# Second attention: the maxima are turned by VectorE and placed by four transfers, and the loops are written out

### What is the reference?

```python
q = _conv1x1(Wq, query).reshape(B_, H, D, Lq)
k = _conv1x1(Wk, context)
v = _conv1x1(Wv, context)
...
attn = jnp.einsum('bhdi,bhdj->bhij', q, k) * scale
attn = jax.nn.softmax(attn, axis=-1)
out = jnp.einsum('bhij,bhdj->bhdi', attn, v).reshape(B_, Cq, Lq)
return _conv1x1(Wo, out) + bo[None, :, None] + query
```

### What does the change do?

Maxima: each S product now takes every fourth query (`q:L:KT`) and not 128 neighbours. `mx` gets 32 columns for each of the four products, of which four are filled. One VectorE transpose turns it in squares of 32 by 32, and because of the stride each head's 512 maxima then lie as four runs of 128 neighbours on four partitions. Four transfers, one for each head, put them into the stack. The sign moves to the fixed row (-1.0 for 1.0). M is now behind the last S of its unit, and S run 12 steps ahead. The PE transposes, the identity matrix, the copy `mrow` and M's place in the ring are gone.

Loops: the hardware loops of all three stages are written out, and waits have constants for register values. GpSimd splits the first inputs ahead of its memsets.

```diff
-            with eng.Fori(1, TURNS - 1) as t:
+            for t in range(1, TURNS - 1):
...
-    AHEAD = 10
+    AHEAD = 12
...
-        mrow = sb("mrow", [HPG, L], F32R)
-        mx = sb("mx", [P, 2, KT, HPG])
-        ident = sb("ident", [P, P])
+        mx = sb("mx", [P, 2, KT, ROWS])
+        mxT = sb("mxT", [P, 2, ROWS, KT])
...
+                if s < UNITS:
+                    out += [("S", s, part)]
+                    out += [("M", s, 0)] * (part == NST - 1)
...
-                if i == 9 and lu + 1 < units:
-                    out += [("M", lu + 1, 0)]
...
-                        mm = pe.matmul(psum[:, bank + x % 2, :], QKS[rows, slot, pair, q * P:(q + 1) * P],
+                    mm = pe.matmul(psum[:, bank + x % 2, :], QKS[rows, slot, pair, q:L:KT],
...
-                        bank = ring_bank(t, c)
-                        for q in range(KT):
-                            mm = pe.transpose(psum[0:HPG, bank, q * P:(q + 1) * P], mx[:, v % 2, q, :],
-                                              ident[:, :])
-                        mm.then_inc(ring_filled, 1)
...
-                        act.activation(mrow[:, :], psum[0:HPG, c.piece % ST_BANKS, :], ACT.Copy,
-                                       scale=-1.0).then_inc(ring_done, 1)
...
+            dve.memset(mx[:, :, :, :], 0.0).then_inc(mx_filled, 1)
...
-                dve.memset(QKS[:, slot, :, L:2 * L].bitcast(F32), 1.0).then_inc(fixed_rows, 1)
+                dve.memset(QKS[:, slot, :, L:2 * L].bitcast(F32), -1.0).then_inc(fixed_rows, 1)
...
+                if kind == "M":
+                    dve.wait_ge(gen_released, end)
+                    if v >= 2:
+                        dve.wait_ge(max_loaded, 16 * HPG * (v - 1))
+                    dve.transpose(mxT[:, v % 2, :, :].rearrange("p r t -> p t r"), mx[:, v % 2, :, :]).then_inc(turned, 1)
...
-                        for a in range(2):
-                            row = HALF * a + STACKED
-                            sp.dma_start(QKS[row:row + 1, v % RING, :, 0:L].bitcast(F32),
-                                         mrow[2 * (1 - a):2 * (1 - a) + 2, :].bitcast(F32)).then_inc(max_loaded, 16)
...
+                    sp.wait_ge(turned, v + 1)
+                    for head in range(HPG):
+                        a, pair = 1 - head // PAIRS, head % PAIRS
+                        row = HALF * a + STACKED
+                        sp.dma_start(QKS[row:row + 1, v % RING, pair, 0:L].bitcast(F32),
+                                     mxT[head:P:ROWS, v % 2, :, :]).then_inc(max_loaded, 16)
```

More of the change, by code:

```diff
@@ L705, in walk @@
             stage_of(0, pair_stages(True, False))
-            with eng.Fori(1, PAIRS - 1) as t:
+            for t in range(1, PAIRS - 1):
                 stage_of(t, pair_stages(False, False))
@@ L956, in attention1 @@
     OBANK = 7
-    AHEAD = 10
+    AHEAD = 12
+    STACK = 16 * 3 * 2
     with ExitStack() as ctx:
@@ L1041, in attention1 @@
         PROLOGUE += [("S", 1, i) for i in range(AHEAD)]
[L1043 to L1050, removed]
-            for i in range(NST):
[L1052 to L1061, removed]
-                if i in (7, 11, 15):
[L1063 to L1068, removed]
@@ new lines, in step @@
+        def step(u):
+            g, b, even = u % GROUPS, u // GROUPS, u % 2 == 0
+            out = [("RL", b - 1, 0)] * (g == 0 and b > 0)
+            for i in range(NST):
+                out += [("ST", u, i)]
+                s, part = u + 1 + (i + AHEAD) // NST, (i + AHEAD) % NST
+                if s < UNITS:
+                    out += [("S", s, part)]
+                    out += [("M", s, 0)] * (part == NST - 1)
+                if i == 2 and even and u + 3 < UNITS:
+                    out += [("STACK", u // 2 + 1, 1)]
+                if i == 3 and u > 0:
+                    out += [("AV", u - 1, KT - 1)]
+                if i == 4 and even and u >= 4:
+                    out += [("OC", u // 2 - 2, 0)]
+                if i in (7, 11, 15):
+                    out += [("AV", u, i // HPG - 1)]
+                if i == 5 and even and u + 4 < UNITS:
+                    out += [("Q", u // 2 + 2, 0)]
+                if i == 13 and even and u + 4 < UNITS:
+                    out += [("K", u // 2 + 2, 0), ("SPLIT", u // 2 + 2, 0)]
+                if i in (5, 13) and g == 1 and b + 1 < B:
@@ L1069, in step @@
                     out += [("V", b + 1, i // 8)]
-                if i in (5, 13) and g == 3 and not (first and b == 0):
+                if i in (5, 13) and g == 3 and b > 0:
                     out += [("OUT", b - 1, i // 8)]
-                if i == 8 and g == 1 and not last:
+                if i == 8 and g == 1 and b + 2 < B:
                     out += [("XL", b + 2, 0)]
-                if i == 8 and g == 3 and not last:
+                if i == 8 and g == 3 and b + 2 < B:
                     out += [("X", b + 2, 0), ("X", b + 2, 1)]
-                if i == 9 and lu + 1 < units:
-                    out += [("M", lu + 1, 0)]
@@ L1078, in step @@
-                if i == 9 and even:
-                    out += [("R", lu // 2 - 1, 0)] * before
+                if i == 9 and even and u >= 2:
+                    out += [("R", u // 2 - 1, 0)]
                 if i == 10 and not even:
[L1081 to L1084, removed]
-            return out
@@ L1087, in after @@
[L1087 to L1094, removed]
+                    out += [("STACK", (u + 3) // 2, 0)] * (u + 3 < UNITS)
+                    out += [("OH", u // 2 - 1, 0)] * (u >= 3)
+                if i == 15 and even and u >= 2:
+                    out += [("SC", u // 2 - 1, 0)]
@@ L1095, in counted @@
+            return out
+        LAST = UNITS // 2 - 1
+        TAIL = [("AV", UNITS - 1, KT - 1), ("OC", LAST - 1, 0), ("R", LAST, 0), ("RL", B - 1, 0),
+                ("SC", LAST, 0), ("OH", LAST, 0), ("OC", LAST, 0), ("OUT", B - 1, 0), ("OUT", B - 1, 1)]
+        def counted(stages):
+            out, ends, c = [], {}, Marks(0, 0)
             for kind, v, x in stages:
@@ L1100, in counted @@
                     end = ends.get((2 * v + x - RING, NST - 1))
+                if kind == "M":
+                    end = ends[v]
                 out.append((kind, v, x, c, end))
-                c = after(kind, x, c)
+                gen = kind in ("V", "OUT") or (kind == "S" and x % 2 == 1)
+                c = Marks(c.use + gen, c.piece + (kind in ("ST", "Q", "K")))
                 if kind == "ST":
                     ends[v, x] = c.piece
[L1105 to L1131, removed]
+                if kind == "S":
+                    ends[v] = c.use
+            return out
+        WALK = counted(PROLOGUE + [s for u in range(UNITS) for s in step(u)] + TAIL)
         block = ctx.enter_context(nc.Block())
@@ L1240, in _, with ring_bank @@
-            pe.sem_inc(av_done, KT)
-            walk(pe, stages)
+            def ring_bank(c):
+                if c.piece >= ST_BANKS:
+                    pe.wait_ge(ring_done, c.piece - ST_BANKS + 1)
+                return c.piece % ST_BANKS
+            for kind, v, x, c, end in WALK:
+                if kind in ("Q", "K", "V") and x == 0:
+                    b = v if kind == "V" else v // 2
+                    pe.wait_ge(x_lo, 2 * b + (1 if kind == "Q" else 2))
+                    if v == 0:
+                        pe.wait_ge(w_lo, "QKV".index(kind) + 1)
+                if kind in ("Q", "K"):
+                    m = 0 if kind == "Q" else 1
+                    cs = slice((v % 2) * P, (v % 2 + 1) * P)
+                    bank = ring_bank(c)
+                    for ct in range(CT):
+                        mm = split_product(pe, psum[:, bank, :], W_hi[:, m, ct, cs], W_lo[:, m, ct, cs],
+                                           X_hi[:, m, ct, :], X_lo[:, m, ct, :], ct == 0, ct == CT - 1)
+                    mm.then_inc(ring_filled, 1)
+                if kind == "V":
+                    bank = claim(c)
+                    for k in range(2):
+                        ks = slice((2 * x + k) * P, (2 * x + k + 1) * P)
+                        for ct in range(CT):
+                            mm = split_product(pe, psum[:, bank, k * C:(k + 1) * C],
+                                               X_hi[:, 1, ct, ks], X_lo[:, 1, ct, ks],
+                                               W_hi[:, 2, ct, :], W_lo[:, 2, ct, :], ct == 0, ct == CT - 1)
+                    mm.then_inc(gen_filled, 1)
+                if kind == "S":
+                    slot, q, pair, a = v % RING, x // HPG, x // 2 % PAIRS, 1 - x % 2
+                    if x == 0:
+                        pe.wait_ge(stack_loaded[slot], (v // RING + 1) * STACK)
+                    bank = claim(c) if x % 2 == 0 else GEN[c.use % len(GEN)]
+                    rows = slice(a * HALF, a * HALF + STACKED)
+                    mm = pe.matmul(psum[:, bank + x % 2, :], QKS[rows, slot, pair, q:L:KT],
+                                   QKS[rows, slot, pair, L:2 * L], start=True, stop=True)
```

(217 more changed lines are left out.)

206 lines of the change are left out of this document (6 added, 200 removed).

### What did one profiled run look like?

The page is one execution under the profiler, slowest core; times in us unless marked ns, Lnnn a source line. Parts: engine busy times, 40 slices in busy tenths (PEclk is TensorE's granted clock), DMA queues, the critical chain, the costliest instruction groups (busy, mean ns, idle before and its releaser), DMA issues. The chain is left out here.

```text
span 1563.3 us, 22857 instructions
## 1 busy us (share of the span) xinstructions
PE 1362.4 (87%) x7712; PEld 895.3 (57%) x7712; DVE 914.2 (58%) x1144; ACT 649.8 (42%) x1174; POOL 583.6 (37%) x576
## 2 busy tenths in 40 slices
PE   5898989989898984399999999957999998999993
PEld 3676766657676752287888888843444443444331
DVE  5487878787787866313232321146867767767750
ACT  3233333333333322234232322213766766766671
POOL 3143434333443424154100001043456646647533
PEclk9899999999999976599999999976999999999986
DMA  5433433333333320440202001027464564564521
GB/s 187 105 90 91 112 93 91 103 102 99 103 95 89 86 65 14 143 142 32 81 1 81 0 4 51 1 90 126 72 122 112 103 119 111 98 122 88 99 64 55
DMA packets 71473, 134.53 MB, mean 86 GB/s; under 512 B 17944, under 2 KB 23456, under 8 KB 71376
## 3 DMA queue, kind: packets, MB, share of 16 engines
q1 hardware_dynamic: 62864, 123.15, 32.7%
q0 software_dynamic: 8224, 9.52, 2.2%
q10 hardware_dynamic: 288, 0.59, 0.1%
HBM read 56.65 MB, written 13.21 MB: 45 GB/s over the span
## 5 line engine op out<-in xcount | busy, mean ns | idle before, releaser
L1298 DVE TENSOR_REDUCE a_mx<-ps 128x2 f32<-128x1024 f32 x256 | 309.0, 1223 | 118.1 <-PE ps L1196 118.1
L1260 ACT ACTIVATE a_PT<-ps 128x512 f32<-128x512 f32 x512 | 272.8, 595 | 109.7 <-PE ps L1216 105.6
L245 POOL TENSOR_TENSOR a_PT<-a_PT 128x256 f32<-128x256 f32 (+1 forms) x128 | 148.8, 1191 | 296.9 <-PE ps L353 296.9
L1216 PE MATMUL ps<-a_QKS 49*128 49x512 f32 x512 | 199.4, 465 | 18.7 <-ACT a_PT L1260 12.0
L1196 PE MATMUL ps<-a_QKS 48*128 48x512 f32 x512 | 197.3, 484 | 18.0 <-DMA a_QKS<-a_srcM 13.1
L842 DVE TENSOR_TENSOR m_g_lo<-m_g,m_g_hi 128x512 fp32r<-128x512 f32 x64 | 46.8, 732 | 266.2 <-ACT m_g_hi L788 265.6
L1216 PEld LDWEIGHTS ps<-a_QKS 49*128 49x128 f32 x512 | 83.6, 190 | 178.7 <-ACT a_PT L1260 132.9
L449 DVE TENSOR_REDUCE a_mx<-ps 128x1 f32<-128x512 f32 x256 | 163.3, 680 | 33.1 <-PE ps L306 32.9
L405 ACT ACTIVATE a_PT<-ps 128x512 f32<-128x512 f32 x256 | 137.8, 594 | 77.8 <-PE ps L333 76.0
L1226 PE MATMUL ps<-a_PT,a_V 128*32 128x512 f32 x1024 | 139.9, 619 | 0.2 <-ACT a_PT L1260 0.2
L784 ACT ACTIVATE m_g<-ps,m_b_col 128x512 f32<-128x512 f32 x64 | 44.1, 689 | 223.5 <-PE ps L36 223.5
(11 more groups left out here) (139 smaller groups left out, 2617.3 us busy)
## 6 DMA issues: line engine op xcount, KB each, us to landing
a_QKS<-a_srcM SPq DMA_DIRECT2D x128, 128.0 KB, 5.1
a_QKS<-a_srcA SPq DMA_DIRECT2D x126, 96.0 KB, 2.2
a_QKS<-a_srcB SPq DMA_DIRECT2D x126, 96.0 KB, 2.2
a_QKS<-a_srcC SPq DMA_DIRECT2D x126, 96.0 KB, 2.2
a_stage<-hT SPq DMA_DIRECT2D x32, 256.0 KB, 2.8
m_stage<-w SPq DMA_DIRECT2D x16, 512.0 KB, 4.8
a_QKS<-a_srcA SPq DMA_DIRECT2D x64, 128.0 KB, 4.6
a_recips<-recips_rows POOLq DMA_DIRECT2D x32, 256.0 KB, 3.9
```

The source lines that it names most:

```text
L245: eng.tensor_tensor(PT[:, head, 0:n], PT[:, head, 0:n], PT[:, head, n:2 * n], ALU.add).then_inc(step_sem, 1)
L1216: pe.matmul(psum[:, bank, :], QKS[rows, slot, pair, L + kt * P:L + (kt + 1) * P], QKS[rows, slot, pair, 0:L], start=True, stop=True).then_ ...
L1260: act.activation(PT[:, kt, 2 * a + pair, :], psum[:, c.piece % ST_BANKS, :], ACT.Exp, scale=SCALE).then_inc(ring_done, 1)
L1298: dve.tensor_reduce(mx[:, v % 2, q, pair:pair + 3:2], psum[:, bank:bank + 2, :], AX_X, ALU.max).then_inc(gen_released, 1)
```

### How long did it take before?

| | |
|---|---|
| Time, median of 3 runs | 1569.63 us (1568.73 to 1570.86) |
| The profiled execution | 1565.07 us, span 1563.3 us |
| Second attention in the trace | from about 1020 us to the end |
| TensorE busy | 1362.4 us, 87% of the span |
| VectorE / ScalarE / GpSimd busy | 914.2 / 649.8 / 583.6 us |
| Mean granted TensorE clock | 0.925 of full speed |

### Faster or slower?

The changed kernel took 1591.0 us (median of 4 runs, 1586.99 to 1594.23) against 1569.18 us before (median of 4 runs, one more than in the table of the kernel before). The medians are 21.8 us apart. The profiled execution took 1586.99 us with a span of 1585.2 us, 21.9 us longer than the span before.

What follows compares the result with a forecast made beforehand. TensorE was taken to set the pace, busy 94.89 us in 100 in the second attention's steady stretch. Savings of 24.6 and 4 us less 6 and 5 us gave about 18 us: 1552 us, 8 in 10 between 1539 and 1576.

Steps and rivals of the forecast that it cites:

- the move of the maxima in SyncE's queue: SyncE in the second attention: four transfers for two go out early in the unit, with over ten steps of slack; no cost.
- The written-out loops and the longer lead of scores: Loops written out and S running further ahead: counted as nothing, since the trace shows no TensorE wait that they end.
- The PE transposes: Four TensorE transposes a unit removed in the second attention: 0.77 us a unit saved, 24.6 us in 32 units.
- The 4 us from the wait for the maxima: The 6.4 us wait for the row of maxima should mostly go, maxima being ready some six steps earlier; 4 us saved.
- The strided loads: Score weight loads at a stride of four elements, 512 loads mostly under the streaming: some 6 us newly exposed.
- The rival named in the prediction: Strided loads take twice as long, half the addition exposed: 512 x 98 ns = 50 us, about 1595 us; slower had 0.18.
- the 1.2 us allowed: One added VectorE transpose a unit, at most 1223 ns: 39 us in an engine that waited 118.1 us for TensorE.
- The 5 us put down for TensorE running into VectorE: VectorE may give back 5 us of the saving where TensorE now runs into it.

### Why was the prediction wrong?

It said 18 us faster, 1552 us; the kernel took 1591.0 us, and by the ratio of the runs it became 27 us slower.

**The main cause.** Turning the maxima earlier moved a wait that also held back SyncE's queue. SyncE takes its list in order. Before, its wait for the maxima stood between the load of the next inputs (2 x 512 KB) and the transfers that stack Q and K, and kept them 13.6 us apart. After, that wait stands ahead of both, and the stack goes out 2.1 us behind the start of the load (1.1 us in another of these units). It takes 7 to 8 us to land where it took about 4, and the scores S, the next work of TensorE, wait for it. Five of 32 units (6, 10, 14, 18 and 22) took 98.2 us for 70.5, 27.7 us more. Against 13.8 us for an ordinary unit they are 29 us too long, of which 15.6 us are the five waits themselves. In the one looked at closely the wait was 3.7 of 6.1 us, and products at 1.2 GHz behind it gave the rest. With the input load moved one unit earlier and nothing else, the changed kernel took 1564.97 us, ratio 0.9998 to the kernel before, and the five units took 73.6 us. With the input load moved right ahead of the stack and nothing else, the kernel before took 1607.99 us, ratio 1.0271, and the five units took 101.8 us. Not all of the longer landing is the load's: with the load moved away the stack still took 5.3 to 6.5 us, beside transfers of the reciprocals from GpSimd's queue.

**The step that failed.** The prediction charged the move of the maxima in SyncE's queue at nothing: the four transfers go out early, "behind them more than ten steps of slack". For the maxima themselves that held: the wait for them fell from 6.4 to 3.5 us. What the move does to the other transfers of the same queue was no term of the sum, though the trace before had waits for the stack already, 13.1 us in six places. In its place the runs showed five units 27.7 us longer, because load and stack had become neighbours.

**The longer lead.** "The written-out loops and the longer lead of scores I take as nothing: the trace shows no wait of TensorE that they end." Asking only which waits end was a mistake too, since the question was also which waits begin. With scores 10 steps ahead again in place of 12 and nothing else changed, the kernel took 1568.64 us, ratio 1.001, so the lead was not nothing either. But the one trace of that kernel, a longer execution of 1577.79 us, has the same five units at 95.7 us. Where the shorter executions gained their time is open.

**The PE transposes.** Predicted at 0.77 us a unit. With neighbouring queries in the weight loads an ordinary unit takes 13.7 us in the kernel before and 13.1 in the changed one, and with strided loads 14.4 and 13.8: 0.6 us, 19 us in 32 units. The mechanism was right, the size a little high. The 4 us from the wait for the maxima came to 2.9 us.

**The strided loads.** This term of the sum was mis-sized: 6 us, the loads being "mostly under the streaming". Each takes 307 ns for 196, and of the 111 ns more 46 ns reach the pace of TensorE: 0.73 us a unit, 23 us in 32 units (an estimate), which is more than the transposes gave back. So even without the long units little was left to win, which fits the changed kernel with its input load moved: it is level with the kernel before. With the strided loads alone put into the kernel before it took 1578.52 us, ratio 1.0059, 9 us more; its waits for ScalarE and for the stack fell by 7.3 us, and the rest of the difference to 23 us was not traced. The rival named in the prediction had this mechanism at 50 us, about twice what it measured, and would have given 1595 us; that the kernel came out near it, at 1591.0 us, is luck, as the larger part of the loss came from SyncE's order. The Trainium skill (SBUF — State Buffer, "Door 1: The DMA port swizzle") says that an access which crosses to a new 16-byte line pays a penalty. A stride of four 4-byte elements does so at each element, and 307 ns for 196 agrees.

**VectorE.** The transpose takes 409 ns, well under the 1.2 us allowed; VectorE still waits for TensorE. The 5 us put down for TensorE running into VectorE did not come: the waits of S for a maximum were 4.9 us before and 4.7 us after.

**What stays open.** The second attention began at 1022.0 to 1025.4 us in the five profiled kernels with written-out loops and at 1027.2 to 1028.4 us in the three with hardware loops. That the loops do this was not tried by itself. Nor was the changed kernel run with both an early input load and contiguous weight loads, where by the ordinary units some 19 to 23 us should be had (an estimate from 0.6 and 0.73 us a unit); with neighbouring queries the maxima would also have to be placed in another way, since the transpose puts them into the right order only with the stride. How much of the five waits comes from the longer landing and how much from the time at which the stack is issued was not separated.

### What carries over to other kernels?

A wait in an in-order queue of transfers also spaces everything behind it. Before making such a wait end sooner, or moving it in the queue's order, write down what then goes out back to back, and put large loads that nobody needs soon where they do not stand ahead of one that the critical engine needs next. When an operand's layout is changed to please one engine, price the new stride in every instruction that reads it: 512 small loads at 46 ns exposed outweighed, in the pace of the units, the transposes they made unnecessary.

### What was not expected of the hardware?

- A weight load of 128 columns of 4-byte elements took 196 ns contiguous and 307 ns at a stride of four elements, both in the kernel before and in the changed one when nothing else was altered, and 46 ns of the difference were not hidden behind the products around it.
- Waits of TensorE can cost more than their length: behind one of 3.67 us in the changed kernel the clock was at 1.2 GHz for about 5 us (granted clock 0.51), behind one of 3.95 us, in the kernel before with its input load right ahead of the stack, for about 12 us (0.50). The length of the wait alone does not decide it: in the kernel before a wait of 1.69 us left the clock at 2.4 GHz (1.00 from 1204.6 to 1214.6 us), and behind one of 1.78 us it was at 1.2 GHz for about 3 us (0.50 from 1262.0 to 1265.0 us). The Trainium skill (TensorE: Matmul & The Clock Gate, "Part 1: The HAM clock gate") says that the lower clock is the default state and that activity releases it. The granted clocks of 0.50 and 1.00, and the two spacings seen, 0.43 and 0.23 us for 512 columns, agree.
- Six transfers of 128 KB on SyncE's queue took 3.8 to 4.4 us from issue to landing with little beside them, 5.3 to 6.5 us beside two of 256 KB from GpSimd's queue, and 7.2 to 8.3 us right behind 2 x 512 KB on their own queue with the same two beside them.
